# A graph network on one core: the neighbour weights of layer 3 ahead of its sum by source, the nodes' own part beside it, and gathers ahead of scatters in the last pass

## The edit

- `sum_by_source`: each gathered and normalised group is turned, multiplied by `W2n` and copied to rows `rw` ahead of the sum, so that `NS` holds the products. Its loops go over pairs of groups and no longer group by group. Beside each pair four node tiles of X2 are loaded, normalised, turned and multiplied by `W2s`, and X2 plus this product is stored in a new table `Y` (two node tiles per group).
- `NS` is cleared to the bias row `b2nrow` and not to zero.
- `nodes_sage`: loads `NS` and `Y`; the front is tanh of `NS`, one add, and the norm. The loads of the tiles after next are issued first in the body of SyncE, and the turns of the normalised rows stand between the last products.
- `sage_edges`: gathers of group g + 4 stand ahead of the scatters of group g on GpSimd.

The norm's helpers, `turn` and `rows_of` are as before.

```diff
--- before.py
+++ after.py
     act.dma_start(c.NS.rearrange("(p a) f -> p a f", p=P)[:, a:b, :],
-                  c.zero[:].rearrange("p (a f) -> p a f", a=1).broadcast_to([P, b - a, D])).then_inc(S("sums_clear"), 16)
+                  c.b2nrow[:].rearrange("p (a f) -> p a f", a=1).broadcast_to([P, b - a, D])).then_inc(S("sums_clear"), 16)
 
...
 def sum_by_source(nc, c):
...
@@ sum_by_source, GpSimd: adds and loop
             def adds(g, b):
                 pool.wait_ge(S("acc"), g + 1)
-                pool.wait_ge(S("summed"), g + 1)
-                pool.wait_ge(S("put"), g * 64 + 80)
+                pool.wait_ge(S("summed"), g + 3)
+                if g:
+                    pool.wait_ge(S("put"), g * 64)
                 pool.sem_inc(S("pool_pass"), 1)
...
-                pool.dma_start(scrap[:, k:k + 1], c.ident[:, 0:1]).then_inc(S("put"), 16)
-            for g in range(min(2, d.EM)):
-                gathers(g, g)
-            for g in range(d.EM):
-                if g + 2 < d.EM:
-                    gathers(g + 2, g % 2)
-                adds(g, g % 2)
-            pool.wait_ge(S("put"), d.EM * 64 + 80)
+            for m in starts:
+                for g, b in edges(m + 2):
+                    gathers(g, b)
+                for g, b in edges(m):
+                    adds(g, b)
+            pool.wait_ge(S("put"), EM * 64)
@@ sum_by_source, SyncE
+            def node_loads(m):
+                for n, j in nodes(m):
+                    if n > 7:
+                        sp.wait_ge(S("y"), n - 3)
+                        sp.sem_inc(S("sp_pass"), 1)
+                    sp.dma_start(xn[n % 8][:], node_rows(c.X2, n, N)).then_inc(S(f"node_in{n % 8}"), 16)
+
+            def y_out(m):
+                for n, j in nodes(m):
+                    sp.wait_ge(S("y"), n + 5)
+                    if n == NM - 1:
+                        sp.wait_ge(S(f"y_out{(n - 1) % 4}"), 16 * ((n - 1) // 4 + 1))
+                    sp.sem_inc(S("sp_pass"), 1)
+                    sp.dma_start(node_rows(c.Y, n, N), y[j][:]).then_inc(S(f"y_out{j}"), 16)
+
+            node_loads(0)
+            for m in starts:
+                for g, b in edges(m):
                     sp.wait_ge(S("sbc_used"), g + 1)
                     sp.sem_inc(S("sp_pass"), 1)
-                    sp.dma_start(sbc[b][:], chunk(c.srcRow.rearrange("(a e) -> a e", a=1), g, MAC).broadcast_to([P, MAC])).then_inc(S(f"s_in{b}"), 16)
-            pairs(sp, d.EM, singly(body))
+                    sp.dma_start(sbc[b][:], spread_row(c.srcRow, g)).then_inc(S(f"s_in{b}"), 16)
+                node_loads(m + 2)
+                if m:
+                    y_out(m - 2)
+            y_out(starts[-1])
+            for j in range(4):
+                sp.wait_ge(S(f"y_out{j}"), 16 * ((NM + 3 - j) // 4))
@@ sum_by_source, VectorE
...
+            def with_rows(m):
+                for n, j in nodes(m):
+                    v.wait_ge(S("node_prod"), n + 1)
+                    if n > 3:
+                        v.wait_ge(S(f"y_out{j}"), 16 * (n // 4))
+                    v.tensor_tensor(y[j][:], psN[j][:], xn[n % 8][:], ALU.add).then_inc(S("y"), 1)
+
+            for m in starts:
+                for n, j in nodes(m):
+                    v.wait_ge(S(f"node_in{n % 8}"), 16 * (n // 8 + 1))
+                statistics(lnn, nodes(m), lambda n: xn[n % 8])
+                for g, b in edges(m):
+                    v.wait_ge(S(f"slot{b}"), (g - b) * 32 + 64)
+                statistics(ln, edges(m), lambda g: x[g % 2])
+                if m == 0:
+                    v.wait_ge(S("upper"), 1)
+                    v.wait_ge(S("spare"), 1)
+                    v.tensor_scalar(none[:], c.srcF[:], 0.0, None, ALU.is_lt).then_inc(S("spare_off"), 1)
+                    v.tensor_tensor(spareF[:], spareI[:].rearrange("p m k -> p (m k)"), c.srcF[:], ALU.subtract).then_inc(S("spare_off"), 1)
+                    v.wait_ge(S("spare_off"), 2)
+                if m:
+                    with_rows(m - 2)
+                scales(ln, edges(m))
+                scales(lnn, nodes(m))
+                for g, b in edges(m):
+                    same_source(g, b)
+                for g, b in edges(m):
+                    targets(g, b)
+            with_rows(starts[-1])
@@ sum_by_source, ScalarE
...
-                    g = m + b
+            act.sem_inc(S("rn"), 4)
+            act.sem_inc(S("rw"), 2)
+            act.sem_inc(S("summed"), 2)
+
+            def edge_norm(g, b):
+                act.wait_ge(S("turned"), g + 1)
+                ln.apply(act, b, g, r[b], x[b], S("r"))
+
+            def node_norm(n, j):
+                act.wait_ge(S("node_turned"), n + 1)
+                lnn.apply(act, j, n, rn[j], xn[n % 8], S("rn"))
+
+            for m in starts:
+                some = nodes(m)
+                for n, j in some:
+                    lnn.root(act, j, n)
+                for g, b in edges(m):
+                    ln.root(act, b, g)
+                for g, b in edges(m):
+                    edge_norm(g, b)
+                node_norm(*some[0])
+                for g, b in edges(m):
+                    act.wait_ge(S("turned"), g + 3)
+                    act.activation(flat(rT[b]), flat(psE[b]), ACT.Copy).then_inc(S("rT"), 1)
+                node_norm(*some[1])
+                for g, b in edges(m):
+                    act.wait_ge(S("edge_prod"), g + 1)
+                    act.wait_ge(S("summing"), g + 1)
+                    act.activation(rw[b][:], psE[b][:], ACT.Copy).then_inc(S("rw"), 1)
+                for n, j in some[2:]:
+                    node_norm(n, j)
+                for n, j in some:
+                    act.wait_ge(S("node_turned"), n + 5)
+                    act.activation(rnT[j][:], flat(psN[j]), ACT.Copy).then_inc(S("rnT"), 1)
+                for g, b in edges(m):
                     act.wait_ge(S("summing"), g + 3)
-                    act.wait_ge(S("put"), g * 64 + 16)
+                    if g > 1:
+                        act.wait_ge(S("put"), (g - 1) * 64)
                     act.activation(rows[b][:], ps[b][:], ACT.Copy).then_inc(S("summed"), 1)
-            pairs(act, d.EM, singly(body))
 
         @block.tensor
@@ sum_by_source, TensorE
+            def node_turn(n, j):
+                pe.wait_ge(S("rn"), n + 5)
+                pe.wait_ge(S("y"), n + 1)
+                turn(pe, flat(psN[j]), rn[j], c.ident[:], S("node_turned"))
+
+            for m in starts:
+                some = nodes(m)
+                for g, b in edges(m):
                     pe.wait_ge(S("r"), g + 3)
+                    pe.wait_ge(S("rw"), g + 1)
+                    turn(pe, flat(psE[b]), r[b], c.ident[:], S("turned"))
+                node_turn(*some[0])
+                for g, b in edges(m):
+                    pe.wait_ge(S("rT"), g + 1)
+                    rows_of(pe, psE[b], flat(rT[b]), c.W2n[:], S("edge_prod"))
+                node_turn(*some[1])
+                for g, b in edges(m):
+                    pe.wait_ge(S("rw"), g + 3)
                     pe.wait_ge(S("same"), g + 3)
-                    pe.wait_ge(S("ps_free"), g + 1)
+                    pe.wait_ge(S("summed"), g + 1)
                     for k in range(K4):
                         for e in range(K4):
-                            last = pe.matmul(ps[b][:, k, :], same[b][:, e, k * P:(k + 1) * P], r[b][:, e, :],
+                            last = pe.matmul(ps[b][:, k, :], same[b][:, e, k * P:(k + 1) * P], rw[b][:, e, :],
                                              start=(e == 0), stop=(e == K4 - 1))
                     last.then_inc(S("summing"), 1)
-                for b in pars:
-                    g = m + b
-                    pe.wait_ge(S("summed"), g + 1)
-                    pe.sem_inc(S("ps_free"), 1)
-            pe.sem_inc(S("ps_free"), 2)
-            pairs(pe, d.EM, singly(body))
+                for n, j in some[2:]:
+                    node_turn(n, j)
+                for n, j in some:
+                    pe.wait_ge(S("rnT"), n + 1)
+                    rows_of(pe, psN[j], rnT[j], c.W2s[:], S("node_prod"))
@@ nodes_sage, SyncE
             def load(gb, follows):
                 for g, b in gb:
                     if follows:
-                        sp.wait_ge(S("nsT"), g + 1 - FLY)
+                        sp.wait_ge(S("x3"), g + 1 - FLY)
                         sp.sem_inc(S("sp_pass"), 1)
                     sp.dma_start(ns[b][:], node_rows(c.NS[0:N, :], g, N)).then_inc(S(f"ns_load{b}"), 16)
-                for g, b in gb:
-                    if follows:
-                        sp.wait_ge(S("xa"), g + 1 - FLY)
-                        sp.sem_inc(S("sp_pass"), 1)
-                    sp.dma_start(xin[b][:], node_rows(c.X2, g, N)).then_inc(S(f"x_load{b}"), 16)
+                    sp.dma_start(yin[b][:], node_rows(c.Y, g, N)).then_inc(S(f"y_load{b}"), 16)
 
             def table(gb, n, ready, buf, t, stores, name):
                 for g, b in gb:
@@ -2222,8 +2323,8 @@
```

(225 more changed lines are left out.)

20 lines of the change are left out of this document (6 added, 14 removed).

## The program it belongs to

```python
edge_index = jnp.stack([src, dst])
...
h = jnp.maximum(_layernorm(x, axis=-1), 0.0)          # third layer, here x is X2 of the kernel
x = x + _L2_gnn_ref(h, edge_index, L2_gnn_nbr_w, L2_gnn_self_w, L2_gnn_b)
h = jnp.maximum(_layernorm(x, axis=-1), 0.0)          # fourth layer
x = x + _L3_gnn_ref(h, src, dst, ...)

def _L2_gnn_ref(node_feats, edge_index, nbr_w, self_w, b):
    src, dst = edge_index[0], edge_index[1]
    nbr_features = node_feats[dst]
    nbr_sum = jax.ops.segment_sum(nbr_features, src, num_segments=node_feats.shape[0])
    nbr_msg = jnp.tanh(nbr_sum @ nbr_w + b)
    self_msg = node_feats @ self_w
    return self_msg + nbr_msg

# _L3_gnn_ref: three times
def sage_conv(h, Ws, Wn, b):
    agg = jax.ops.segment_sum(h[edge_src], edge_dst, num_segments=n)
    h_neigh = agg * inv_deg
    return h @ Ws + h_neigh @ Wn + b
h = jax.nn.relu(sage_conv(...))     # 128 to 256, 256 to 256, 256 to 128
```

## Where the time went without the edit

| what | value |
|---|---|
| median of 3 | 7635.19 us |
| the profiled execution's own time, its span | 7628.53 us, 7626.6 us |
| busy: PE, DVE, ACT, POOL | 5082.7 (67%), 4519.8 (59%), 2957.4 (39%), 3784.6 us (50%) |
| sum by source | from about 4130 to 4778 us |
| node stage | from about 4778 to 5960 us |
| last pass over the edges | scatters from 6932.7 us on, to the end |
| HBM read, written | 547.64 MB, 578.72 MB |

### Its profile

The page is one execution under the profiler, slowest core; times in us unless marked ns, Lnnn a source line. Parts: engine busy times, 40 slices in busy tenths (PEclk is TensorE's granted clock), DMA queues, the critical chain, the costliest instruction groups (busy, mean ns, idle before and its releaser), DMA issues. The chain is left out here.

```text
span 7626.6 us, 101500 instructions
## 1 busy us (share of the span) xinstructions
PE 5082.7 (67%) x25189; PEld 3574.3 (47%) x25189; DVE 4519.8 (59%) x12620; ACT 2957.4 (39%) x6468; POOL 3784.6 (50%) x3700
## 2 busy tenths in 40 slices
PE   0788855757857577456344444799999788885444
PEld 0566644435444354354233444577777544453222
DVE  4455547878978788567665444566666433473222
ACT  0566642434625346245200222566666433331000
POOL 3777653553735537215567887000000277564555
PEclk9989967979979799678756766899999999997777
DMA  2455355528255283344143333454445466794333
GB/s 69 146 167 126 117 165 174 186 67 255 92 158 173 76 247 92 103 155 134 51 124 99 62 62 54 153 192 185 185 183 198 150 214 214 244 347 152 105 109 98
DMA packets 775306, 1121.40 MB, mean 147 GB/s; under 512 B 116892, under 2 KB 405932, under 8 KB 774990
## 3 DMA queue, kind: packets, MB, share of 16 engines
q1 hardware_dynamic: 382380, 647.70, 25.7%
q0 software_dynamic: 142192, 236.74, 12.1%
q10 hardware_dynamic: 250516, 234.62, 9.1%
HBM read 547.64 MB, written 578.72 MB: 148 GB/s over the span
## 5 line engine op out<-in xcount | busy, mean ns | idle before, releaser
L1367 POOL DMA_INDIRECT source_rows<-hp_table,idxE x980 | 975.5, 995 | 452.0 <-issue 295.3
L2192 POOL COPY sagen_x_kept<-sagen_rx 128x512 f32<-128x512 f32 x98 | 85.8, 914 | 1168.5 <-DVE sagen_fin L2292 1127.6
L2565 DVE TENSOR_TENSOR sage_gw<-sage_ring,invdeg 128x1024 f32<-128x1024 f32 (+1 forms) x147 | 154.0, 1048 | 780.8 <-DMA sage_ring<-hidden_table,idxS 474.9
L2143 PE MATMUL bysrc_ps<-bysrc_r,bysrc_same 128*128 128x128 f32 x1568 | 294.1, 374 | 355.7 <-ACT bysrc_r L591 351.2
L2477 POOL DMA_INDIRECT sage_ring<-hidden_table,idxS x392 | 393.5, 1004 | 189.1 <-issue 116.2
L2713 PE MATMUL sage_psA<-ident,sage_gw 128*128 128x128 f32 x980 | 181.2, 340 | 439.3 <-DVE sage_gw L2565 438.8
L2143 PEld LDWEIGHTS bysrc_ps<-bysrc_r,bysrc_same 128*128 128x128 f32 x1568 | 285.0, 285 | 365.0 <-issue 357.5
L2639 ACT ACTIVATE sage_new<-sage_psO,bcol 128x512 f32<-128x512 f32 x147 | 101.0, 687 | 804.3 <-PE sage_psO L2732 804.3
L2732 PE MATMUL sage_psO<-sage_agg,Wn 128*128 128x512 f32 x784 | 411.0, 628 | 0.0
L1551 POOL TENSOR_TENSOR msg_gw<-source_rows,alpha 128x512 f32 (+1 forms) x147 | 151.0, 1046 | 439.6 <-PE msg_psA L1804 311.7
L2713 PEld LDWEIGHTS sage_psA<-ident,sage_gw 128*128 128x128 f32 x980 | 143.1, 175 | 464.5 <-DVE sage_gw L2565 464.2
(11 more groups left out here) (410 smaller groups left out, 15436.2 us busy)
## 6 DMA issues: line engine op xcount, KB each, us to landing
hp_table<-chain_hp SPq DMA_DIRECT2D x294, 256.0 KB, 2.7
msg_hd<-hp_table SPq DMA_DIRECT2D x294, 256.0 KB, 2.8
hp_table<-msg_rows ACTq DMA_DIRECT2D x245, 256.0 KB, 4.6
r_x_table<-sagen_rx SPq DMA_DIRECT2D x98, 512.0 KB, 2.6
hidden_table<-sagen_h0row SPq DMA_DIRECT2D x98, 512.0 KB, 2.8
hidden_table<-sagen_h1row SPq DMA_DIRECT2D x98, 512.0 KB, 4.2
hidden_table<-sage_rows ACTq DMA_DIRECT2D x98, 512.0 KB, 4.1
msg_extra<-x_of_dst_T SPq DMA_DIRECT2D x147, 256.0 KB, 4.1
```

Of the source, the lines that this page charges most:

```text
L1367: pool.indirect_dma_start(out=rows[:, m * K4 + k, :], out_offset=None, in_=c.HP[l], in_offset=bass.IndirectOffsetOnAxis(ap=column(c.idxE, ...
L2143: last = pe.matmul(ps[b][:, k, :], same[b][:, e, k * P:(k + 1) * P], r[b][:, e, :], start=(e == 0), stop=(e == K4 - 1))
```

## A guess before measuring

The prediction took the engines' loop to bound the sum by source, TensorE the node stage and GpSimd's issues the last pass. Its terms, 95 - 300 - 200 = -405 us, gave 7230 us, range 7120 to 7345.

## On the chip

Change in run time: -5.3%.

The changed kernel takes 7234.19 us, median of 4 (7222.48 to 7246.4), against 7639.18 us of the kernel before: ratio 0.9471, 95% interval 0.9452 to 0.949. The profiled span is 7236.3 us against 7626.6, 390.3 us less.

| part, from its first instruction to the next part's | before, us | after, us | difference |
|---|---|---|---|
| all ahead of the sum by source (to its first gather) | 4130.1 | 4133.7 | +3.6 |
| sum by source (to the first load of `NS`) | 648.4 | 777.4 | +129.0 |
| node stage (to the first instruction of the edge passes) | 1272.1 | 942.4 | -329.7 |
| edge passes 0 and 1 (to the first scatter) | 882.1 | 887.5 | +5.4 |
| last pass | 693.9 | 495.3 | -198.6 |

The account below looks back on a forecast made before the run.

Parts of the forecast that it names:

- TensorE's work in the node stage: Node stage: TensorE sets the pace; without both 128-column products and two turns a tile takes 9.1 us, not 12.5; about 300 us less.
- The work left per tile: Node stage: taking out the products and turns leaves 721 us of TensorE work for 84 tiles.
- stalls: Node stage: some 6% of new stalls on top of TensorE's remaining work, giving 9.1 us a tile.
- The last pass: Last pass: with gathers ahead of scatters, eight issues bound the loop at 10.4 us, not 14.66; about 200 us less.
- The sum by source: Sum by source: the engines' loop takes 28 to 32 us per pair of groups against GpSimd's 26; about 95 us more.
- The strongest way to a slower kernel: Serial hand-offs in the sum by source, over 50 us a pair (+600), transfers holding the node stage: 7.75 ms; slower 0.02.

## Looking back

### Why the prediction was right

The forecast of 7230 us held: 7234 was measured. Its three parts were -300 us for the node stage, +95 for the sum by source and -200 for the last pass, and came as -330, +129 and -199. That the total lies within 4 us is luck: the first part is 30 us off and the second 34 us the other way.

**The main cause: TensorE's work in the node stage.** The forecast said that TensorE sets this stage, and that taking both 128-column products and two turns per tile off it shortens a tile from 12.5 to 9.1 us. Measured from one group of four tiles to the next it was 12.48 us and is 9.26, and the stage went from 1272 to 942 us. With as much TensorE work put back alone, the stage took 1224 us and the kernel 7512.3 us instead of 7234; so about 280 of the 330 us are TensorE's work, one for one, and the transfers, up from 182 to 246 GB/s, didn't hold it back. The other 48 us came with the lighter VectorE and ScalarE and the new order of loads and turns, which that run kept. Two terms inside were off and nearly cancelled. The work left per tile was forecast as 721 / 84 = 8.6 us and is 9.2, 99.2% of 9.26; stalls were forecast at 0.5 us and are 0.07 (before: 0.54). The first error comes from subtracting busy times of groups: each counts its pipelined tail, as groups of four turns in the changed kernel show, each of which lasts 0.60 us though the next starts after 0.44:

```profile
5406.58 0.60 PE L2453 MATMUL sagen_psA<-ident,sagen_hT 128*128 128x128 f32 x4
5407.02 0.60 PE L2453 MATMUL sagen_psB<-ident,sagen_hT 128*128 128x128 f32 x4
5407.45 0.60 PE L2453 MATMUL sagen_psA<-ident,sagen_hT 128*128 128x128 f32 x4
```

The groups taken out summed to 283 us for 84 tiles, 3.37 us each; what left the engine over the stage is (1176.22 - 905.12) / 98 = 2.77 us each. The second: in the old loop TensorE waited 1.59 us per four tiles for ScalarE's hidden rows and 0.58 us for VectorE's sum onto X2; of this 0.30 us are left. Which part of the change took these waits away was only argued: ScalarE's lighter load, or the turns of the next tiles among the last products. For the total, 98 tiles at 3.4 us are 333 us, of which the forecast took 300. Measured are 98 x 3.21 = 315 us in the loop and 15 us at the stage's two ends.

**The last pass.** The forecast was that a scatter waiting for its result held up gathers that VectorE needed ahead of the next result, a loop of 14.66 us, and that gathers first leave eight issues, 10.4 us. The changed loop takes 10.4 us, the pass is 198.6 us shorter, and with this one swap alone in the kernel before the time fell from 7632.5 to 7431.4 us. Right in mechanism and size.

**The sum by source: about the right size for a wrong reason.** The forecast said that the work put on TensorE, ScalarE and VectorE makes their loop (node products, adds, scales, norms, turns, sums) 28 to 32 us per pair of groups against GpSimd's 26, and costs 95 us. The period is 30.9 us and the cost 129 us, but this is the step that failed: that loop does not set the period. With all work on node tiles left out of the stage the kernel took 7242 us, no less than 7234. What sets the period is GpSimd's own order, changed with the loops: both gathers of a pair, then both adds. Adds wait until earlier ones have landed, and with no gathers between the two groups that wait lies bare, 4.9 to 7.1 us per pair; in the pair read closely 24.8 us of issues and 5.3 of waiting make 30.1. With gathers and adds by turns and the gathers two pairs ahead, the kernel took 7174.9 us, 59 us less. The engines' loop can be read from the trace too: from VectorE's first add for `Y`, at 4418.43 us, to the end of the node products at 4442.84 us are 24.4 us, not 28 to 32. The granted clock of the stretch is 0.77, where it was 0.69 before, and the sum's matrix multiplications take 275 ns in the mean and not 374; how much of the shorter loop this is was not tried.

GpSimd's own time accounts for the 129 us. These are its adds in the stage, before and after:

```profile
L2045 POOL DMA_INDIRECT sum_by_src<-bysrc_rows,accI x196 | 319.6, 1631 | 66.4 <-issue 61.3 <-DMA sum_by_src<-bysrc_rows,accI 5.2
...
L2056 POOL DMA_INDIRECT sum_by_src<-bysrc_rows,accI x196 | 312.6, 1595 | 195.4 <-DMA sum_by_src<-bysrc_rows,accI 86.3 <-issue 56.9 <-DVE accI L2146 52.2
```

The idle time ahead of the adds grew by 195.4 - 66.4 = 129.0 us. Adds and gathers themselves are 9.3 us shorter, and a longer first wait for a free buffer, the set-up behind the first gathers and the end of the stage take as much back. The alternating order got 59 us back and not all, as it reached the next bound, a gather that waits until ScalarE has read its buffer.

Why the adds wait at all: the rule is in the Trainium skill, "DMA: Bandwidth & Descriptors", section "Rules for kernel authors", by which an accumulating transfer has to wait for the semaphore of an earlier one on the same bytes. No run here leaves the wait out. The same page, section "Anatomy of one DMA", gives about 2.0 us of fixed cost per transfer, most of it the receipt of the write. Near that figure lie only the gaps at the end of the stage, from the end of a group's last issue to the next group's first: 2.7 us in the changed kernel and 2.6 in the kernel before. In the full pairs the gap is 4.9 to 7.1 us, so there the measurement decides. Eight gathers stand ahead of the adds in these pairs and the node tiles' transfers run beside them; no run separates the two.

The strongest way to a slower kernel, over 50 us a pair and a node stage held by transfers, did not show: 30.9 us a pair, and transfers of 253 GB/s with TensorE at 99%. Its price was added up wrongly: 600 us more in the sum by source, 200 less in the last pass and a node stage as before give 7635 + 600 - 200, about 8.03 ms; 7.75 comes out only if the node stage's 300 us are taken off as well.

### What to carry to other kernels

When work is taken off an engine that is busy for nearly all of a stage (here 96%), count the saving by start-to-start distances and not by the busy time of its groups, and expect it nearly one for one. When loops are regrouped, look at the in-order queue of the engine that issues transfers first: a wait for a landing that other issues used to cover lies bare as soon as two of its kind stand back to back, and a transfer that waits for a result must not stand ahead of those that the result's engine needs. A period that comes out as forecast doesn't prove the loop that was forecast; take the suspected work out and see whether it moves.

### What the runs showed of the hardware

- After four indirect adds from SBUF to the table, the next group's first add could start 4.9 to 7.1 us after the last issue ended, 5.8 in the mean of the full pairs; with the node tiles' work left out it was 4.9 to 7.6 us, 6.6 in the mean. At the end of the stage, with fewer or no gathers ahead, it was 3.4 and 2.7 us, and in the kernel before 2.6. Why less load on the engines makes the landing later is open.
- On GpSimd an indirect gather of 128 rows took 0.94 to 1.02 us to issue and an indirect add 1.55 to 1.63 us in most cases, with 0.30 us between two issues. These times bound the sum by source and the last pass.
- With adds and gathers by turns, an indirect gather that follows a wait for ScalarE took about 2.77 us to issue in 17 of 23 cases, where most others took 0.94 to 1.02. In the other six it took 1.02 or 1.33 us. The cause was not tried.
- TensorE's granted clock in the sum by source was 0.69 with 294 us busy of 648, 0.77 with 448 of 778, and 0.67 with 308 of 793; TensorE is the bound in none of the three. In the changed kernel the mean of a product by `W2n` right after the idle time is 367 ns and that by `W2s` at the end of the pair 275.
